# Cross attention begun in the latent attention's drain, tanh gates, and experts ranked on capped logits

### What does this kernel compute?

```python
x = _layernorm(x + latent_attention(x))
# cross attention
q = feature_map(x @ Wq.T)              # where(q > 0, q + 1, exp(q)), 16 heads
gate = sigmoid(x @ Wg.T + bg)
z = 1 / (q . k_sum + EPS)
x = _layernorm(x + ((q @ kv_summary) * z * gate) @ Wo.T)
# experts
probs = softmax(30 * tanh(x @ w_gate / 30))
mask = top_2_of_8(probs)
out = sum_e (silu(x @ w1[e]) * (x @ w3[e])) @ w2[e] * (probs * mask)[:, e]
x = _layernorm(x + out)
```

### What does the change do?

On TensorE and ScalarE, query 0 and 1, gate 0, the state product and transposition of batch 0 are put between the last steps of the latent attention, in other PSUM banks and in SBUF space that is free by then. Behind the drain, the loops over batches become written-out orders on all four engines. The gate is `1 + tanh(x/2)`, with the factor one half taken into the reciprocal. The feature map is `max(q + 1, exp(-relu(-q)))`, with a relu more on ScalarE and one operation less on VectorE. The second norm's rows are written by ScalarE, not VectorE. The ranking compares the capped logits (tanh) and not the probabilities; counts are per batch and the running sum of earlier batches is kept in `ebase`; row width and offset are folded into the constants; softmax is taken once for all tokens, after the last places and the table of tiles. The last latent output goes to another bank.

```diff
 # ScalarE
-                a.activation(gate[:, b, k, :], PS[b][...], ACT.Sigmoid, bias=bg[:, k:k + 1])
+                a.activation(gate[:, b, k, :], PS[GATE_BANKS[b]][...], ACT.Tanh, scale=0.5, bias=bg[:, k:k + 1])
-                a.activation(eq[:, b % 2, :], PS[4 + b % 2][:, :], ACT.Exp)
+                a.activation(eq[:, b % 2, :], PS[QUERY_BANKS[b]][:, :], ACT.Relu, scale=-1.0)
+                a.activation(eq[:, b % 2, :], eq[:, b % 2, :], ACT.Exp, scale=-1.0)
+            def e_rows(n):
+                act.wait_ge(G["ln_rstd"], n + 1)
+                a.activation(x_row[:, n % NT, :], res[:, n % 4, :], ACT.Identity, scale=rstd[...], bias=nmr[...])
...
 # VectorE, ranking of a batch: on rt (tanh) and no longer on wgt (softmax)
+                other = rt[:, at, :].unsqueeze(2).broadcast_to([P, TPB, NE, NE])
+                own = rt[:, at, :].unsqueeze(3).broadcast_to([P, TPB, NE, NE])
...
 # VectorE, behind the drain
+            e_features(0)
+            d_outputs(NP - 2)
+            d_outputs(NP - 1)
+            e_divide(0)
+            e_features(1)
...
+            d_ln(NT - 2)
+            e_gated(0)
+            d_ln(NT - 1)
+            e_ln(0)
+            e_divide(1)
+            e_features(2)
+            e_gated(1)
+            e_ln(1)
+            r_rank(0)
+            e_divide(2)
+            r_place(0)
+            e_features(3)
+            e_gated(2)
+            r_rank(1)
+            e_ln(2)
+            e_divide(3)
+            r_place(1)
+            e_gated(3)
+            e_ln(3)
+            r_rank(2)
+            r_place(2)
+            r_rank(3)
+            r_top()
+            r_place(3)
...
+            r_soften()
             r_weights()
 # GpSimd
+            e_rstd(4 * NT - 2)
+            e_rstd(4 * NT)
+            e_rstd(4 * NT + 2)
+            r_scatter(0)
+            e_rstd(4 * NT + 4)
+            r_scatter(1)
+            e_rstd(4 * NT + 6)
+            r_scatter(2)
+            r_scatter(3)
 # TensorE, counts of a batch
-                for t in range(2 * b, 2 * b + 2):
-                    for u in range(t):
-                        mm(o, ones16, kept16[:, u, :], start=u == 0, stop=False)
-                    ins = mm(o, before16, kept16[:, t, :], start=t == 0)
+                for t in range(TPB):
+                    kept = kept16[:, 2 * b + t, :].unsqueeze(1)
+                    mm(count[:, t + 1:, :], ones16, kept.broadcast_to([P, TPB - t, NE]), start=t == 0, stop=False)
+                for t in range(TPB):
+                    ins = mm(count[:, t, :], before16, kept16[:, 2 * b + t, :], start=False, stop=t == TPB - 1)
 # TensorE, in the steps of the latent attention
+                if p == NP - 1:
+                    e_query(0)
+                if p == NP:
+                    e_gate(0)
+                if p == NP + 2:
+                    e_query(1)
+                if p == NP + 3:
+                    e_attend(0)
...
                     d_out(2 * (b - 1))
+                if p == NP + 3:
+                    e_transpose(0)
 # TensorE, behind the drain
+            e_out(0)
+            e_attend(1)
+            e_query(2)
             to_xT(2, B - 1)
+            e_gate(1)
+            e_transpose(1)
+            to_xT(3, 0)
+            e_out(1)
+            r_logits(0)
+            e_attend(2)
+            e_query(3)
+            e_gate(2)
+            r_count(0)
+            e_transpose(2)
+            to_xT(3, 1)
+            r_logits(1)
+            e_out(2)
+            e_attend(3)
+            e_gate(3)
+            r_count(1)
+            e_transpose(3)
+            to_xT(3, 2)
+            e_out(3)
+            r_logits(2)
+            r_count(2)
+            to_xT(3, 3)
+            r_logits(3)
+            r_count(3)
```

More of the change, by code:

```diff
@@ L86 @@
 EXP_W = 2 * KT * FI + FM * E
+ROW_W = E + 2
 C_ID, C_WMASK, C_PAR, C_BLK, C_HM, C_TRI, C_COS, C_SIN, C_THR, C_EROW, C_TILE, C_TOK, C_N = (
@@ L93 @@
 KBANKS = (4, 5, 0, 1)
+GATE_BANKS, QUERY_BANKS = (2, 7, 7, 7), (0, 1, 1, 1)
 def constants():
@@ L295, in build @@
         late = Region(NE * EXP_W, N2 + N1 + N3 - NE * EXP_W)
-        eq = late.cut(2, 512)
-        qf = late.cut(2, KT, S)
+        eq = w_qkv[:, :, 0:2 * E]
+        qf = w_ff[:, 0, :].bitcast(F32).rearrange("p (s k t) -> p s k t", s=2, k=KT)
+        gate = w_x0
+        before16, ones16 = w_ff[:, 1, 0:P], w_ff[:, 1, P:2 * P]
         eat = late.cut(2, KT, S)
         eav = late.cut(2, TPB, E)
-        late.start(9984 - (NE * EXP_W - N2 - N1))
-        gate = late.cut(B, KT, S)
-        router_at = late.at
+        router_at = 9984 - (NE * EXP_W - N2 - N1) + B * KT * S
         late.start(0)
@@ L325, in build @@
         kept16 = late.cut(NT, NE, dt=BF16)
-        before16 = late.cut(P, dt=BF16)
-        ones16 = late.cut(P, dt=BF16)
+        rank = late.cut(NT, NE)
+        ebase = late.cut(B, NE)
         tok_rows = late.cut(2, NT, dt=U32)
@@ L611, in _ @@
                 rstd_of(2 * NT + n, centre=True)
+            pool.wait_ge(G["ld_x01"], 160)
+            g.tensor_scalar(bg[:, :], bg[:, :], 0.5, None, ALU.mult).then_inc(G["const_set"], 1)
             def norm_p(p):
@@ L626, in _, with e_rstd, r_scatter @@
                         rstd_of(3 * NT + 2 * (b - 1) + t)
[L627 to L636, removed]
+            def e_rstd(n):
+                for t in range(TPB):
+                    rstd_of(n + t, centre=True)
+            def r_scatter(b):
+                pool.wait_ge(G["r_rows"], 2 * b + 2)
+                pool.wait_ge(G["ln_done"], 4 * NT + 2 * b + 2)
+                if b == 0:
                     pool.wait_ge(G["const_set"], 10)
-                for t in range(2 * b - 4, 2 * b - 2) if b >= 2 else ():
+                for t in range(2 * b, 2 * b + 2):
                     for c in range(TOPK):
@@ L950, in _, with e_gate, e_exp, r_tanh @@
             act.wait_ge(G["d_w_sb"], 3 * NT)
+            def e_gate(b):
+                act.wait_ge(G["e_g"], b + 1)
+                if b == 0:
+                    act.wait_ge(G["const_set"], 11)
+                for k in range(KT):
+                    a.activation(gate[:, b, k, :], PS[GATE_BANKS[b]][:, k * S:(k + 1) * S], ACT.Tanh, scale=0.5,
+                                 bias=bg[:, k:k + 1]).then_inc(G["e_sig"], 1)
+            def e_exp(b):
+                act.wait_ge(G["e_q"], b + 1)
+                if b >= 2:
+                    act.wait_ge(G["e_qf"], b - 1)
+                a.activation(eq[:, b % 2, :], PS[QUERY_BANKS[b]][:, :], ACT.Relu, scale=-1.0).then_inc(G["x_neg"], 1)
+                act.wait_ge(G["x_neg"], CP * B + b + 1)
+                a.activation(eq[:, b % 2, :], eq[:, b % 2, :], ACT.Exp, scale=-1.0).then_inc(G["e_exp"], 1)
+            def e_rows(n):
+                act.wait_ge(G["ln_rstd"], n + 1)
+                a.activation(x_row[:, n % NT, :], res[:, n % 4, :], ACT.Identity, scale=rstd[:, n % 4:n % 4 + 1],
+                             bias=nmr[:, n % 4:n % 4 + 1]).then_inc(G["ln_done"], 1)
+            def r_tanh(b):
+                act.wait_ge(G["r_log"], b + 1)
+                a.activation(rt[:, 2 * b:2 * b + 2, :], PS[7][:, 0:TPB * NE].rearrange("p (t e) -> p t e", t=TPB), ACT.Tanh,
+                             scale=1.0 / CAP).then_inc(G["r_act"], 1)
             NP = B * PAIRS
@@ L987, in _ @@
                     xT_copy(2, b - 1)
[L989 to L1008, removed]
-            xT_copy(2, B - 1)
[L1010 to L1019, removed]
+            e_exp(1)
+            e_gate(0)
+            for n in (4 * NT - 2, 4 * NT - 1):
+                e_rows(n)
+            e_exp(2)
+            xT_copy(2, B - 1)
+            e_gate(1)
+            for n in (4 * NT, 4 * NT + 1):
+                e_rows(n)
+            xT_copy(3, 0)
+            r_tanh(0)
+            for n in (4 * NT + 2, 4 * NT + 3):
+                e_rows(n)
+            e_exp(3)
+            e_gate(2)
+            xT_copy(3, 1)
+            r_tanh(1)
+            e_gate(3)
+            for n in (4 * NT + 4, 4 * NT + 5):
+                e_rows(n)
+            xT_copy(3, 2)
+            r_tanh(2)
+            for n in (4 * NT + 6, 4 * NT + 7):
+                e_rows(n)
+            xT_copy(3, 3)
+            r_tanh(3)
+            act.wait_ge(G["r_v"], 1)
+            a.activation(rt, rt2, ACT.Exp, scale=CAP).then_inc(G["r_exp"], 1)
             def m_rows(i, slot, used=None):
@@ L1458, in _, with r_rank @@
                         ln_end(3 * NT + 2 * (b - 1) + t)
[L1459 to L1476, removed]
+            def r_rank(b):
                 at = slice(2 * b, 2 * b + 2)
                 dve.wait_ge(G["r_act"], b + 1)
[L1479 to L1492, removed]
+                other = rt[:, at, :].unsqueeze(2).broadcast_to([P, TPB, NE, NE])
+                own = rt[:, at, :].unsqueeze(3).broadcast_to([P, TPB, NE, NE])
                 step(v.tensor_tensor(rcm2, other, own, ALU.is_equal))
@@ L1496, in r_choose @@
                 link(v.tensor_tensor(rcmp, rcmp, rcm2, ALU.add))
```

(220 more changed lines are left out.)

42 lines of the change are left out of this document (12 added, 30 removed).

### What does the profiler show before the change?

How to read it: one execution, slowest core, us unless ns; L and a number is a source line. 1 busy time by engine, 2 the same in 40 slices (tenths; PEclk the granted TensorE clock), 3 DMA queues, 4 the chain that set the end, 5 groups by cost and what they waited for, 6 DMA issues and landing times.

```text
span 799.9 us, 13833 instructions
## 1 busy us (share of the span) xinstructions
PE 662.8 (83%) x4776; PEld 537.7 (67%) x4777; DVE 493.8 (62%) x1134; ACT 431.4 (54%) x1114; POOL 205.9 (26%) x353
## 2 busy tenths in 40 slices
PE   5887879999999999769879999996885089999960
PEld 4665679988988988535456777775664077777750
DVE  1676765676585674577556565654376556767735
ACT  3888845564564474458676564644311156565622
POOL 2454500040000000101223343433024413333324
PEclk9999999999999999979999999999996589999995
DMA  8994000220302200160110000000941211111114
GB/s 307 375 324 114 1 1 2 83 83 25 112 30 76 90 1 1 58 206 1 33 48 1 1 2 1 2 1 1 374 178 41 80 28 46 47 46 46 46 40 151
DMA packets 31922, 62.03 MB, mean 78 GB/s; under 512 B 2452, under 2 KB 26776, under 8 KB 29624
## 3 DMA queue, kind: packets, MB, share of 16 engines
q1 hardware_dynamic: 29848, 56.04, 20.7%
q0 software_dynamic: 2016, 5.22, 1.9%
HBM read 45.80 MB, written 15.55 MB: 77 GB/s over the span
## 4 chain that ended last, share of the span: by engine, by line
PE 45%; ACT 19%; DVE 17%; DMA 7%; issue 5%; POOL 4%; SPq 1%; another core or an unknown queue 0%; POOLq 0%; ACTq 0%; DVEq 0%
PE banks L1683 25%; PE bank L1683 21%; ACT arena L728 5%; ACT arena L968 5%; DVE U_split L1167 4%; DMA ys<-arena 4%; ACT U_split L747 3%; DMA arena<-xs 2%; DVE mx L1121 1%; DVE dmx L1449 1%; POOL arena L652 1%; ACT arena L975 1%; POOL xs L642 1%; DVE arena L1406 1%; ACT arena L766 1%
## 5 line engine op out<-in xcount | busy, mean ns | idle before, releaser
L1683 PE MATMUL banks<-U_split 128*128 128x512 f32 (+1 forms) x616 | 148.7, 354 | 5.4 <-DVE U_split L1167 2.6
L1683 PE MATMUL bank<-U_split 128*128 128x256 f32 (+1 forms) x864 | 115.7, 290 | 17.5 <-DVE U_split L1167 16.1
L1683 PEld LDWEIGHTS bank<-U_split 128*128 128x128 f32 x864 | 108.7, 194 | 22.2 <-issue 16.5
L747 ACT ACTIVATE U_split<-arena 128x1024 fp32r (+6 forms) x122 | 97.2, 821 | 28.8 <-DVE arena L1602 11.5
L1683 PEld LDWEIGHTS banks<-U_split 128*128 128x128 f32 x616 | 97.0, 190 | 22.8 <-issue 7.4
L1683 PE MATMUL banks<-cst,arena 128*128 128x128 f32 (+1 forms) x594 | 87.9, 279 | 25.4 <-DMA arena<-xs 19.7
L1683 PEld LDWEIGHTS banks<-cst,arena 128*128 128x128 f32 (+1 forms) x594 | 68.7, 142 | 40.3 <-issue 17.1
L544 POOL TENSOR_SCALAR rstd<-mv 128x1 f32<-128x1 f32 x48 | 11.8, 246 | 324.5 <-DVE mv L1099 301.8
L1683 PE MATMUL banks<-arena 128*128 (+4 forms) x632 | 84.8, 382 | 8.3 <-ACT arena L968 5.0
L968 ACT ACTIVATE arena<-banks,dmx 128x128 f32<-128x128 f32 (+1 forms) x128 | 52.1, 419 | 55.1 <-DVE dmx L1449 55.1
L617 POOL TENSOR_SCALAR arena<-arena,dri 128x128 f32<-128x128 f32 (+1 forms) x128 | 52.4, 428 | 92.0 <-DVE dri L1417 92.0
(11 more groups left out here) (216 smaller groups left out, 1174.1 us busy)
## 6 DMA issues: line engine op xcount, KB each, us to landing
arena<-in_w_exp SPq DMA_DIRECT2D x8, 1536.0 KB, 14.2
xs<-arena SPq DMA_DIRECT2D x8, 1032.0 KB, 14.1
arena<-in_ctxT SPq DMA_DIRECT2D x4, 1601.0 KB, 7.1
arena<-in_ctx SPq DMA_DIRECT2D x4, 1536.0 KB
arena<-in_w_f SPq DMA_DIRECT2D x3, 1024.0 KB, 11.8
arena<-xs SPq DMA_DIRECT2D x23, 129.0 KB
w_x<-in_w_x SPq DMA_DIRECT2D x9, 256.0 KB, 7.5
arena<-in_w_oh SPq DMA_DIRECT2D x1, 2048.0 KB, 8.1
```

The lines of the kernel that those rows point to most:

```text
L747: a.activation(r32(out), src, ACT.Copy, **k).then_inc(G[s], 1)
L1683: return nc.tensor.matmul(o, w, x, start=start, stop=stop, **k)
```

### What were the times without the change?

| | |
|---|---|
| median of 3 runs | 798.17 us (795.62 to 800.41) |
| profiled execution, its span | 801.73 us, 799.9 us |
| TensorE matmul busy | 662.8 us (83%) |
| VectorE busy | 493.8 us (62%) |
| ScalarE busy | 431.4 us (54%) |
| GpSimd busy | 205.9 us (26%) |
| granted TensorE clock, mean | 0.933 |

### What was predicted before the run?

Behind a nearly full TensorE, chains of waits in drain, cross attention and routing were taken as the bound, the expert stage waiting for the last places. 5.5 + 1.3 + 13 = about 20 us off 798 gives 778 us, range 766 to 789.

### What happened to the run time?

Run time went down by 2.9%.

The changed kernel takes 775.5 us (median of 4 runs) against 798.28 us before: 22.8 us less, ratio 0.9714 with the 95% interval 0.9685 to 0.9744. One of the four runs, 787.04 us, fell in a slower state that any kernel can meet, and is left out of the ratio; the other three have a median of 774.78 us.

A forecast was written before the change was run, and what follows sets the result against it.

The forecast's parts named there:

- early start: Latent attention's drain: two query projections, gate projection, state product and transposition move in, hiding 5 to 6 us of work.
- table loads: Gates and exponentials of the cross attention: tanh for sigmoid needs no table change, taking 1.28 us off the chain.
- routing's tail: Third batch's statistics to last places: 29.3 us falls to an estimated 16 us, taking 13 us off.
- last batch's output and norm: Behind the third batch's statistics: some 6 us of the 16 us estimated to remain.
- transposition and logits, rank, count and places: Last batch, behind the third batch's statistics: 4 us of the 16 us estimated to remain.
- wait of 3.67 us: Last count before the last places: said to take 3.67 us alone before; after, the count needs four small products.
- Softmax behind the places: Routing: expected before its run that only the last batch's six small operations stand on the chain, 1.5 to 2 us.
- slack: Behind the last places: scatters and first gather keep their length; weight loads and table have slack.
- feared blocking of the four queues: Fixed engine orders delay the last latent output and last reciprocal roots by 20 us or more: 800 us or somewhat more.

### Why the total was right and some of its terms were not

The prediction of 778 us, 20 us less, met 775.5 us, 22.8 us less. The gain arose where it said, ahead of the experts. The stretch from the first maximum of the second layer's latent attention to the last places of the experts' tokens took 227.5 us in the profile before and 202.5 us after: 24.9 us less. From the first gather of the experts' tokens to the end it was 163.3 us and is 162.8.

The main cause is the early start of the cross attention in the latent attention's drain. With its five pieces (two query projections, a gate projection, a state product, a transposition) put back behind the drain, all else as changed, that stretch took 211.4 us and the kernel 782.46 us: 8.9 us of the 24.9 us in the trace, the largest of the parts that were undone alone. Next come tanh gates (6.5 us: with sigmoids back the stretch took 209.0 us and the kernel 781.97 us) and the ranking on capped logits (3.9 us: with the softmax back in front of it the stretch took 206.4 us and the kernel 781.92 us). This order is that of one trace each; the medians of these three runs are within 0.6 us of each other. Counts per batch gave 0.2 us. With all four undone the stretch took 221.85 us and the kernel 792.31 us, and the four sum on the trace, 19.5 us singly and 19.3 together. The last 5.6 us belong to the new order of the engines with the other small edits, which weren't split, and to a stalled last count in the profile before.

That the total came out near is in part luck. The terms for the early start and the table loads, 5.5 and 1.3 us, were far too small, and the 13 us for the routing's tail a little too large: up to the third batch's statistics (of the norm behind its cross attention) the sum had 6.8 us where the trace has 13.8, and behind them 13 us where it has 11.2.

- **Early start, said 5.5 us, measured 8.9.** The step counted TensorE's own work that fits into the holes. It left out that the first batch's chain also goes under cover: exponential, feature map, division, transposition and gating. With the pieces behind the drain, 9.0 us passed between the last latent output and the end of the first gating; in the changed kernel that gating ended 1.5 us before the last latent output. On the latent side the pieces cost 1.6 us. With the pieces behind the drain the last batch's output products also ran slower, 3.50 us against 1.89 at full clock: 1.6 us that the step had no term for.
- **Table loads, said 1.3 us, measured 6.5.** The step took the one load of 1.28 us on the chain before. In the old order gates stand in a block, and two loads serve gates and exponentials. In the new order gates and exponentials alternate, and sigmoids there need five loads between them, three of them on the chain of waits: 3.8 us. TensorE idles meanwhile, and its granted clock falls from full to half for a while: a mean of 0.66 from 565 to 570 us and of 0.85 from 580 to 585 us, where the changed kernel has 1.00. There sixteen products took 2.6 us more. The term was sized by the old order though the tanh is what lets the new one stand. The Trainium skill, "ScalarE: Activation LUTs", section "What ACT_TABLE_LOAD costs", gives about 1283 ns for a load and some 1380 ns of drain with it. The trace agrees on the first, 1.28 us, but not on the second, and the measurement decides: with sigmoids, ScalarE's relu ended at 563.01 us, the load ran from 563.03 to 564.31, and the exponential began at 564.33. The same page, section "Table sets: the hidden batching unit", puts exponential and tanh in one set; the trace agrees, with no load between 540 us and the one for the experts' first silu at 611.75 us.
- **Routing tail, said 13 us, measured 11.2.** From the third batch's statistics to the last places 29.3 us became 18.1; 16 had been forecast. The size was near, the reasons partly not. The forecast had 6 us for the last batch's output and norm, and they took 11.0 (582.56 to 593.59 us); transposition and logits took 4.0 us as forecast, and rank, count and places 3.1 us, not 4. The step also blamed a wait of 3.67 us before on the products of the last count. With the running count over all earlier tokens put back, 23 products took 0.77 us against 0.27 us for four, and the kernel 775.98 us. With counts per batch in the kernel before, that wait left the trace, yet the time stayed at 799.74 us against 798.9 us. Why the last count was late by 3.1 us in the profile before isn't known.
- **Softmax behind the places.** Before the run with the softmax put back I held only the last batch's few operations to be on the chain. All four batches' were, some 1.3 us each: in VectorE's fixed order those of the first three stand in front of later batches' work.
- **What kept its length.** Places to first gather took 7.8 us and takes 7.7 us, so scatters, weight splits and tile table had the slack that the prediction gave them. The feared blocking of the four queues by each other came only small: GpSimd reached the last batch's reciprocal roots 0.9 us behind their statistics (589.52 to 590.38 us), held up by the scatters of the second batch, where 20 us had been feared.

### What carries over to other kernels?

When a next stage starts inside the last one's drain, price the whole chain of its first batch across all engines, not only the matmul work that fits the holes. Before interleaving functions on ScalarE, count the table loads of the new order: a function from the set that is already loaded can decide whether the order pays. A wait can also cost more than its length: look at TensorE's granted clock behind it. An operation for a batch that looks idle is on the chain when the next batch's critical work stands behind it on the same engine.

### What was not expected of the hardware?

In the kernel before, VectorE began its next operation behind the last count 3.1 us after the count's 23 products had ended by the trace (624.49 us):

```profile
623.71 0.78 PE L1683 MATMUL bank<-arena 128*128 128x8 bf16 x23 [4.10 <-DVE arena L1498]
627.63 0.17 DVE L1507 TENSOR_TENSOR arena<-bank,cst 128x16 f32<-128x16 f32 x1 [3.70 <-remote]
```

The same number of products, put into the changed kernel, let VectorE go on at 599.40 us, 0.03 us after their end. The profile puts the wait down to another core or an unknown queue. The signals recorded in the same trace say more: the count's own signal came at 627.61 us, 0.02 us ahead of VectorE, as it did in the three counts before. So it was TensorE's signal that came late, and no run here shows why.

The start of the latent attention moved between 396.8 and 403.0 us from profile to profile with nearly the same work ahead of it, so a difference of a few microseconds in single runs is better read from the stretch that an edit touches.
